# First layer of a two-layer recurrent kernel: the fifth tree level chosen for two tiles at a time

**Profiler page.** One profiled execution on the slowest core, in us unless ns is written; L12 is line 12 of the kernel. 1 busy time (PEld: TensorE's weight loads), 2 busy tenths in 40 slices (PEclk: granted clock), 3 DMA queues, 4 the chain that ended last, 5 costly groups with the idle time before them and its releaser, 6 DMA issues.

```text
span 1548.2 us, 31156 instructions
## 1 busy us (share of the span) xinstructions
PE 1310.2 (85%) x9368; PEld 894.1 (58%) x9368; DVE 1263.4 (82%) x4138; ACT 1223.6 (79%) x3366; POOL 945.3 (61%) x1472
## 2 busy tenths in 40 slices
PE   6888888788888766799579999999999999999986
PEld 3555666565666543444246666666666666666665
DVE  3267978879796899368689999999999999899985
ACT  2256869778796978577479989989989989989985
POOL 0326463545546463047788778778778778777752
PEclk9989889988998958699799999999999999999998
DMA  4348685767768696269701101111101111111234
GB/s 112 124 149 308 199 311 190 274 218 270 245 211 310 214 362 240 86 181 294 265 22 34 44 12 44 44 44 34 43 12 44 44 44 34 22 33 44 68 94 112
DMA packets 152391, 210.31 MB, mean 136 GB/s; under 512 B 68256, under 2 KB 105504, under 8 KB 152096
## 3 DMA queue, kind: packets, MB, share of 16 engines
q0 software_dynamic: 36864, 134.76, 25.0%
q1 hardware_dynamic: 114240, 70.93, 16.5%
q10 hardware_dynamic: 1120, 2.64, 0.5%
HBM read 168.97 MB, written 26.74 MB: 126 GB/s over the span
## 4 chain that ended last, share of the span: by engine, by line
PE 23%; ACT 17%; issue 8%; POOL 2%; DVE 1%; ACTq 0%; DVEq 0%; POOLq 0%
ACT lo_s_ps L1793 5%; PE lo_qk_ps L1488 4%; PE lo_h_ps L1599 3%; PE lo_s_ps L1551 3%; PE lo_o_ps L1589 2%; ACT L1882 2%; ACT lo_sq L1775 2%; PE lo_v_ps L1499 2%; ACT prepared_then_rounds L1853 2%; PE lo_h_ps L1611 1%; PE lo_s_ps L1538 1%; ACT prepared_then_rounds L1801 1%; PE lo_o_ps L1521 1%; PE lo_ft_ps L1571 1%; PE lo_o_ps L1571 1%
## 5 line engine op out<-in xcount | busy, mean ns | idle before, releaser
L343 POOL DMA_INDIRECT wide<-in_table,l_idx x128 | 128.0, 1000 | 223.3 <-DVE l_idx L825 132.7
L1793 ACT ACTIVATE lo_s_ps<-lo_s_ps,lo_nmx,lo_rn 128x128 f32<-128x128 f32 x504 | 219.5, 439 | 2.0 <-DVE lo_nmx L2107 1.6
L343 POOL DMA_INDIRECT l_rows<-in_table,l_idx x128 | 124.2, 971 | 92.8 <-DVE l_idx L832 56.5
L1982 POOL TENSOR_TENSOR lo_de_kS<-lo_de_S,lo_de_ops 128x384 f32<-128x384 f32 x128 | 159.2, 1244 | 10.0
L448 PE MATMUL l_S<-pre,l_AT 128*128 128x144 f32 (+3 forms) x832 | 133.2, 313 | 24.7 <-ACT l_AT L657 24.0
L666 ACT ACTIVATE l_rows<-l_rows,l_act 128x128 f32<-128x128 f32 x512 | 153.1, 387 | 1.0
L666 ACT ACTIVATE wide<-wide,l_act 128x128 f32<-128x128 f32 x512 | 153.1, 387 | 1.0
L783 DVE CUSTOM_DVE_ANT_0 wide<-wide,xn_tok 128x128 f32<-128x128 f32 x512 | 147.9, 353 | 7.3 <-DMA wide<-in_table,l_idx 5.2
L783 DVE CUSTOM_DVE_ANT_0 l_rows<-l_rows,xn_tok 128x128 f32<-128x128 f32 x512 | 150.7, 358 | 2.5 <-issue 2.4
L448 PEld LDWEIGHTS l_S<-pre,l_AT 128*128 128x128 f32 (+2 forms) x832 | 120.7, 213 | 53.0 <-ACT l_AT L657 38.8
L424 PE MATMUL l_log<-l_xT,top_in 128*128 128x512 f32 (+1 forms) x192 | 124.9, 743 | 17.9 <-ACT l_AT L657 16.3
(11 more groups left out here) (328 smaller groups left out, 3672.4 us busy)
## 6 DMA issues: line engine op xcount, KB each, us to landing
lo_VE<-lo_V SPq DMA_DIRECT2D x64, 128.0 KB, 2.4
scratch_ops<-prepared_then_rounds SPq DMA_DIRECT2D x4, 1792.0 KB, 7.3
lo_de_ops<-scratch_ops SPq DMA_DIRECT2D x16, 448.0 KB, 4.1
lo_de_qo<-scratch_qo SPq DMA_DIRECT2D x16, 256.0 KB, 4.5
scratch_qo<-prepared_then_rounds SPq DMA_DIRECT2D x7, 512.0 KB, 8.7
x_tok<-in_x SPq DMA_DIRECT2D x8, 256.0 KB, 5.3
wide<-in_table,l_idx POOLq DMA_INDIRECT x128
l_rows<-in_table,l_idx POOLq DMA_INDIRECT x128
```

What stands on the lines that cost most here:

```text
L343: pool.indirect_dma_start(rows[L][:, r % SLOTS, p, :], None, a[f"table{L}"], bass.IndirectOffsetOnAxis(ap=at[:, p:p + 1], axis=0)).then_in ...
L1793: ins = act.activation(here, here, ACT.Exp, scale=rn[:, v % 2, j, 2 * k + e:2 * k + e + 1], bias=nmx[:, j, e, k:k + 1], accum_out=sums[:, ...
L1982: link(pool.tensor_tensor(kS[:], both, by_key(n, U0, 3), ALU.mult))
```

**Old kernel.**

| what | value |
|---|---|
| median of three runs | 1495.79 us (1495.1 to 1496.27) |
| span of the profiled execution | 1548.2 us |
| DVE busy over the span | 1263.4 us (82%) |
| ACT busy over the span | 1223.6 us (79%) |
| POOL busy over the span | 945.3 us (61%) |
| DVE, products of level 5 (L783, l_rows) | 150.7 us, x512 |
| DVE, products of level 4 (L783, wide) | 147.9 us, x512 |
| POOL, gathers of level 4 (L343, wide) | 128.0 us busy, 223.3 us idle before |
| POOL, gathers of level 5 (L343, l_rows) | 124.2 us busy, 92.8 us idle before |

**Computes.**

```python
logits = x @ W_in.T + b_in
act = gelu(logits)                           # exact gelu
act4 = act.reshape(B, P=4, G, FAN=4)
decisions = argmax(act4, axis=-1)            # first of equals
for d in range(5):
    moves = take_along_axis(decisions, current)
    current = next_platform + FAN * (current - platform) + moves
mask = sum(one_hot(n, G) for n in nodes)
new_logits = (act4 * mask[..., None]).reshape(B, HID) @ W_out.T
x = x + recurrent(xn) * silu(new_logits)
```

**Patch.**

`choose5` works on two tiles at once, twice a group, in place of one tile four times. Four times each child's parent number plus the tree's base is taken once a group (`bases5`), so that each choice ends with one subtraction. The gelu of level 4 keeps four tiles' results. The order changes with it: on DVE the first pair is chosen behind the products of the third tile of level 4, the second pair where tile 2 was chosen, and tile 3 no longer at the head of the next round; on POOL the level-5 gather of tile 1 goes right behind that of tile 0; on ACT the gelu of level 4's last tile goes ahead of the gelu and the scaling of level 5's first tile.

```diff
-        rel5 = sb("l0_rel5", [P, TREES])
-        idx = {..., 5: sb("l0_idx5", [P, SLOTS, TREES], U32)}
+        base45 = sb("l0_base45", [P, 2, GT * TREES])
+        idx = {..., 5: sb("l0_idx5", [P, GT, TREES], U32)}
-        actv = {L: sb(f"l0_act{L}", [P, 2, PICK]) for L in (4, 5)}
+        actv = {4: sb("l0_act4", [P, GT, PICK]), 5: sb("l0_act5", [P, 2, PICK])}
 # POOL, gather(5, r)
-                    pool.wait_ge(idx5_ready.sem, idx5_ready.after(r))
+                    pool.wait_ge(idx5_ready.sem, idx5_ready.after(r // 2))
 # POOL, the round
                     gather(5, GT * (g - 1) + 0)
+                    gather(5, GT * (g - 1) + 1)
                 if on(g):
                     gather(4, GT * (g) + 0)
-                if on(g - 1):
-                    gather(5, GT * (g - 1) + 1)
-                if on(g):
                     gather(4, GT * (g) + 1)
 # ACT, the round
                 if on(g - 3):
+                    gelu_picks(4, GT * (g - 3) + 3)
                     gelu(5, GT * (g - 3) + 0)
-                    gelu(4, GT * (g - 3) + 3)
+                    scale_rows(4, GT * (g - 3) + 3)
 # DVE
-            def choose5(r):
-                dve.wait_ge(act_ready[4].sem, act_ready[4].after(r))
-                moves(actv[4][:, r % 2, :]..., 1, mx[:, 0:TREES], ...)
-                at = rel4[:, r // GT % 2, r % GT * TREES:(r % GT + 1) * TREES]
-                ch.link(dve.scalar_tensor_tensor(rel5[:], at, float(FAN), mw[:, 0:TREES], ALU.mult, ALU.subtract))
-                dve.tensor_tensor(idx[5][:, r % SLOTS, :], rel5[:], w["base5"][:], ALU.add).then_inc(idx5_ready.sem, 1)
+            def bases5(h):
+                ch.mark(dve.scalar_tensor_tensor(base45[:, h % 2, :], rel4[:, h % 2, :], float(FAN), w["base5"][:], ALU.mult, ALU.add))
+            def choose5(h, q):
+                dve.wait_ge(act_ready[4].sem, act_ready[4].after(GT * h + 2 * q + 1))
+                n = 2 * TREES
+                moves(actv[4][:, 2 * q:2 * q + 2, :]..., 2, mx[:, 0:n], ...)
+                dve.tensor_tensor(ids(idx[5][:, 2 * q:2 * q + 2, :]), base45[:, h % 2, n * q:n * (q + 1)], mw[:, 0:n], ALU.subtract).then_inc(idx5_ready.sem, 1)
 # DVE, the round
-                if on(g - 4):
-                    choose5(GT * (g - 4) + 3)
                 if on(g - 2):
                     choose(g - 2, 2)
...
                 if on(g - 3):
-                    choose5(GT * (g - 3) + 0)
+                    bases5(g - 3)
                     dots(4, GT * (g - 3) + 2)
+                    choose5(g - 3, 0)
...
                 if on(g - 3):
-                    choose5(GT * (g - 3) + 1)
                     dots(5, GT * (g - 3) + 0)
...
                 if on(g - 3):
-                    choose5(GT * (g - 3) + 2)
+                    choose5(g - 3, 1)
```

More of the change, by code:

```diff
@@ L203, in layer0_phase @@
         t1, t2 = sb("l0_t1", [P, GT * PICK]), sb("l0_t2", [P, GT * PICK])
-        rel5 = sb("l0_rel5", [P, TREES])
-        idx = {4: sb("l0_idx4", [P, 2, GT * TREES], U32), 5: sb("l0_idx5", [P, SLOTS, TREES], U32)}
+        base45 = sb("l0_base45", [P, 2, GT * TREES])
+        idx = {4: sb("l0_idx4", [P, 2, GT * TREES], U32), 5: sb("l0_idx5", [P, GT, TREES], U32)}
         rows = {4: m["wide"][:].rearrange("p (s t x) -> p s t x", s=SLOTS, t=TREES), 5: sb("l0_rows5", [P, SLOTS, TREES, ROW])}
         pick = {L: sb(f"l0_pick{L}", [P, 2, PICK]) for L in (4, 5)}
-        actv = {L: sb(f"l0_act{L}", [P, 2, PICK]) for L in (4, 5)}
+        actv = {4: sb("l0_act4", [P, GT, PICK]), 5: sb("l0_act5", [P, 2, PICK])}
+        act_of = lambda L, r: actv[L][:, r % (GT if L == 4 else 2), :]
         ftop = sb("l0_ftop", [P, 2, GT, D])
@@ L337, in gather @@
                 else:
-                    pool.wait_ge(idx5_ready.sem, idx5_ready.after(r))
-                    at = idx[5][:, r % SLOTS, :]
+                    pool.wait_ge(idx5_ready.sem, idx5_ready.after(r // 2))
+                    at = idx[5][:, r % GT, :]
                 if r >= SLOTS:
@@ L659, in gelu, with gelu_picks, scale_rows @@
             def gelu(L, r):
+                gelu_picks(L, r)
+                scale_rows(L, r)
+            def gelu_picks(L, r):
                 act.wait_ge(pick_ready[L].sem, pick_ready[L].after(r))
-                act.activation(actv[L][:, r % 2, :], pick[L][:, r % 2, :], ACT.Gelu).then_inc(act_ready[L].sem, 1)
+                act.activation(act_of(L, r), pick[L][:, r % 2, :], ACT.Gelu).then_inc(act_ready[L].sem, 1)
+            def scale_rows(L, r):
                 act.wait_ge(act_ready[L].sem, act_ready[L].after(r))
@@ L665, in gelu @@
                     z = rows[L][:, r % SLOTS, p, (FAN + f) * D:(FAN + f + 1) * D]
-                    ins = act.activation(z, z, ACT.Copy, scale=actv[L][:, r % 2, k:k + 1])
+                    ins = act.activation(z, z, ACT.Copy, scale=act_of(L, r)[:, k:k + 1])
                     if k % 4 == 3:
@@ L825, in choose @@
                     dve.tensor_tensor(idx[4][:, h % 2, :], out, w["base4"][:], ALU.add).then_inc(idx4_ready.sem, 1)
-            def choose5(r):
-                dve.wait_ge(act_ready[4].sem, act_ready[4].after(r))
-                moves(actv[4][:, r % 2, :].rearrange("p (j t f) -> p j t f", j=1, f=FAN), 1, mx[:, 0:TREES], t1[:, 0:PICK], t2[:, 0:PICK], mw[:, 0:TREES])
-                at = rel4[:, r // GT % 2, r % GT * TREES:(r % GT + 1) * TREES]
-                ch.link(dve.scalar_tensor_tensor(rel5[:], at, float(FAN), mw[:, 0:TREES], ALU.mult, ALU.subtract))
-                dve.tensor_tensor(idx[5][:, r % SLOTS, :], rel5[:], w["base5"][:], ALU.add).then_inc(idx5_ready.sem, 1)
+            def bases5(h):
[3 more added lines that the diff above has]
+                n = 2 * TREES
+                moves(actv[4][:, 2 * q:2 * q + 2, :].rearrange("p j (t f) -> p j t f", f=FAN), 2, mx[:, 0:n], t1[:, 0:2 * PICK], t2[:, 0:2 * PICK], mw[:, 0:n])
+                dve.tensor_tensor(ids(idx[5][:, 2 * q:2 * q + 2, :]), base45[:, h % 2, n * q:n * (q + 1)], mw[:, 0:n], ALU.subtract).then_inc(idx5_ready.sem, 1)
             def scan(h):
@@ L2353, in lay_out @@
     a["base4"] = np.broadcast_to(np.tile(np.arange(TREES, dtype=f) * FAN ** 4 + OFF[4], GT)[None], (P, GT * TREES))
-    a["base5"] = np.broadcast_to(np.arange(TREES, dtype=f)[None] * FAN ** 5 + OFF[5], (P, TREES))
+    a["base5"] = np.broadcast_to(np.tile(np.arange(TREES, dtype=f) * FAN ** 5 + OFF[5], GT)[None], (P, GT * TREES))
     a["iota1"] = np.broadcast_to(np.tile(np.arange(FAN, dtype=f), FAN)[None], (P, PICK))
@@ L2385 @@
     W0T=[P, 4 * P], lnw0=[P, D], lnb0=[P, D], iota=[P, FAN ** (TOP - 1)], iota1=[P, PICK], first=[P, PICK],
-    base4=[P, GT * TREES], base5=[P, TREES])
+    base4=[P, GT * TREES], base5=[P, GT * TREES])
 SHAPES1 = dict(
```

**Predicted.** The prediction took DVE, the fullest engine (48.57 of 50 us), to bound the first layer's rounds. It gives up 2.0 us a group, 16 us over eight groups, counted at 12 us: 1484 us expected, between 1474 and 1495.

**Effect.** Run time went down by 0.62%.

The changed kernel takes 1486.69 us (median of four, 1486.19 to 1491.11) against 1496.03 us before in the same sessions. The ratio is 0.9938 with a 95% interval from 0.9919 to 0.9956: 9.3 us faster.

The account below looks back on a forecast made before the run.

Parts of the forecast that it names:

- What was removed: On DVE, level 5's choices: 4.4 us a group become 2.4 us with pairs, giving up 2.0 us a group, 16 us in all.
- The discount: In the first layer's rounds: only three quarters of 16 us, 12 us, counted, as 15.2 us of waits precede the choices.
- That less work for DVE shortens the rounds: First layer's rounds: DVE is fullest, 48.57 of 50 us, so time off its list shortens them, except where it waits anyway.
- The order was called harmless: First tile's choice comes about 4.4 us later, but its rows are needed some 11 us later and POOL's issue takes about 4.
- The early gelu lets the second pair go without a wait: On ACT, the early gelu was claimed to spare DVE's second pair any wait; no size was given.
- The rival, rows of level 5 landing late,: DVE waits some 3 us a group for level 5's first tile, 24 us against 16 saved: 1504 us; chance of slower 0.11.

**Why the prediction held, and where steps of it missed.**

**The main cause.** 104 small instructions less on DVE, the busiest engine of the rounds (45.74 of 50 us in one stretch after): 6.4 of the 9.3 us. With the order of the changed kernel kept on every engine and only the choices made one tile at a time again, the kernel took 1494.12 us, 0.9981 of before instead of 0.9938, and the two 95% intervals (0.9967 to 0.9996 and 0.9919 to 0.9956) do not touch. The other 2.8 us are the new order. This is shown for the order of the changed kernel only: with the merge of a finished group put behind the statistics in both, the kernel with the pairs took 1485.85 us and the one tile by tile 1489.1 us, 1.8 us apart by their ratios to before, and the intervals overlap.

**What was removed** was sized well. The prediction had 1.10 us for one tile's choice and an estimate of 1.1 us for a pair, 16 us over eight groups. The trace of the changed kernel has 1.06 us a pair and 0.09 us for the numbers prepared once a group (the instruction starts at 271.47 and the next at 271.56 us). With 1.09 us a tile in a second profile of the kernel before (300.30 to 301.39 us), that is 32 x 1.09 less 16 x 1.06 and 8 x 0.09: 17.2 us.

**The discount was mis-sized, and its reason was wrong.** The prediction counted three quarters of the 16 us, 12 us, because time would drown in waits in front of the choices (15.2 us). The instructions by themselves gave 6.4 us, some four tenths. By the traces the rest came back elsewhere: in front of the merge of a finished group, which needs rows that PE has turned. There DVE waits 6.7 us when the pairs are chosen tile by tile and 14.3 us when they are chosen at once. The whole of DVE's waits in the first layer rose from 72.0 to 81.5 us: 9.5 us, which taken from the 17.2 us of removed work leaves 7.7. The two profiled spans, 1492.6 and 1484.7 us, are 7.9 us apart, and the timed runs 6.4. The waits in front of the choices came from a profiled execution that was 52 us too long; in the second profile of the kernel before they are 1.0 us over the same 400 us and after 1.1 us, so no time could drown there. The wait in front of the merge stood in that first trace too, over 160 to 560 us:

```profile
DVE l_t L862 <- PE l_acc L489: 9.4, 4, 3.7
```

**That less work for DVE shortens the rounds** was the ground of the forecast, and for the full rounds it hardly held. From one merge to the next they take 61.84 us tile by tile and 61.66 us with the pairs at once, with some 2.1 us less for DVE to do; from the first merge to the fifth 2.6 of some 8.6 us are won, and the larger part, 3.8 us, after the fifth. So by these two traces time came back in front of the merge whether it was taken out just ahead of it or behind it, and being the busiest engine did not make DVE the one that sets the pace there. What does set it is not shown. Nor is it shown that this wait by itself costs the time: with the merge put later and the pairs at once it fell from 14.3 to 7.5 us, and the kernel went only from 0.9938 of before (0.9919 to 0.9956) to 0.9922 (0.9898 to 0.9946).

**The order was called harmless**, worth nothing by itself. It was worth 2.8 us (0.9981 of before with an interval of 0.9967 to 0.9996, the order changed and the instructions as before). So two misses, 5.6 us too much on one term and 2.8 us too little on the other, partly cancel: 1484 us was forecast and 1486.69 us came, and that this is so close is in part luck.

**The early gelu lets the second pair go without a wait:** this held, and it weighed more than the sentence said. With ACT's order put back the second pair waits 31.3 us over eight groups and the kernel takes 1498.65 us, 1.0016 of before. The shorter list pays nothing without it.

**The rival, rows of level 5 landing late,** was priced at 3 us a group. DVE waited 1.9 us for them in all. POOL does stand longer for the numbers of level 5, 55.2 us in seven waits between 160 and 560 us where it was 35.5 us in the second profile of the kernel before, but the rows still land in time: two sets of products are enough to hide the issue and the landing.

**What stays open:** whether the order of the gathers on POOL pays (with it put back 1490.35 us, 0.9942 to 0.9974, overlapping the changed kernel), which move of the new order made the 2.8 us, what sets the pace of the full rounds, and what the removed instructions are worth with the merge later.

**What to carry to other kernels.**

Small instructions in a chain cost by their number: the choice for two tiles at once took 1.06 us where one tile took 1.09 us, so batch such steps and take out whatever can be prepared once. Then look for the next place where the engine meets another, since time taken out can come back as waiting there. What a shorter list is worth is read from the length of a round, and the engine's busy share does not tell it. A batch also needs its last input earlier than the single steps did; the producer's order has to change with it, or the gain is lost in one wait, as here with 31.3 us.

**What the runs showed of the hardware.**

The width of these small instructions hardly matters: the four that find the moves start 0.19 to 0.21 us apart at 16 elements a partition, 0.21 to 0.23 us apart at 32 and 0.25 to 0.26 us apart at 64.

One product of 128x128, 0.34 us as a rule, takes up to 2.1 us in the kernels before and after. On DVE and then on POOL, after:

```profile
260.24 1.72 DVE L789 CUSTOM_DVE_ANT_0 wide<-wide,xn_tok 128x128 f32<-128x128 f32 x1
...
261.88 1.41 DVE L789 CUSTOM_DVE_ANT_0 wide<-wide,xn_tok 128x128 f32<-128x128 f32 x1
...
263.54 0.34 DVE L789 CUSTOM_DVE_ANT_0 wide<-wide,xn_tok 128x128 f32<-128x128 f32 x1
```

```profile
260.51 1.28 POOL L354 TENSOR_TENSOR l_n<-l_n,lnw 128x512 f32<-128x512 f32 x1
261.87 1.27 POOL L355 TENSOR_TENSOR l_n<-l_n,lnb 128x512 f32<-128x512 f32 x1
```

Two products run as long as POOL's two instructions of 128x512 beside them, and the products are short again when these end; the same two stand there in each of the eight groups. The Trainium skill, SBUF — State Buffer, section "Who interferes with whom", says that a DVE instruction with two inputs in SBUF contends with a GpSimd instruction that reads SBUF. The 1.72 and 1.41 us agree with it. It does not explain the gain: the products of level 4 take 161.1 us in all before and 161.3 us after, those of level 5 145.1 and 148.4 us.
